# Graph attention in spans of 64 nodes: 128-edge slots and column halves

## What was changed

A chunk is 128 edges. The first edge stretch has one tile to a slot: 879 slots instead of 464, with the ring at 16 slots instead of 12. Attention cuts the nodes into 98 windows of 64; its 928 slots of one tile are worked in 464 pairs. Its tables are made between the node pass and the first edge stretch, after which `att` is cleared. A tile's message sum goes out as two halves of the columns, one in output partitions 0 to 63 and one in 64 to 127 of one bank; VectorE adds each tile separately. Queries are stored in DRAM and read back by SyncE into a ring of four windows. GpSimd keeps the eight heads of the first tile and ScalarE the eight of the second. The last stretch follows the new layout of `att`.

```diff
-CHUNK = 2 * P
+CHUNK = P
+WINDOW = P // 2
 RING = 4
-LONG = 12
+LONG = 16
...
+    POOL_HEADS = 8
...
 # first edge stretch: GpSimd, VectorE, TensorE
-                for t in range(2):
-                    pool.indirect_dma_start(
-                        out=xg_in[:, it.r, t, :], out_offset=None, in_=xg_dram,
...
+                pool.indirect_dma_start(
+                    out=xg_in[:, it.r, :], out_offset=None, in_=xg_dram,
...
-                    for t in range(2):
-                        last = nc.vector.tensor_scalar(onehot_w[:, it.r, t, :], column[:, :],
...
+                    nc.vector.tensor_scalar(onehot_w[:, it.r, :], column[:, :], slot_scalar(dst_in_block, it),
+                                            slot_scalar(weight_of, it), ALU.is_equal, ALU.mult).then_inc(onehot_w_ready, 1)
...
+                    nc.tensor.matmul(bank[:, it.r % 2, 0:P], xg_in[:, it.r, :], onehot_w[:, it.r, :],
+                                     start=True, stop=True).then_inc(summed, 1)
...
 # between the node pass and the first edge stretch, VectorE (TensorE has the matching sums)
+            count_passed(window_start)
+            find_later(window_halves, window_later_ready)
+            find_chunks(window_halves, window_counted, window_selects_ready)
...
+            nc.vector.memset(att[:, 0:NW * HALF - 6 * NS], 0.0).then_inc(windows_ready, 1)
...
 # attention, GpSimd
-                    nc.gpsimd.tensor_tensor(*message_of(it, 0), ALU.mult).then_inc(message0_ready, 1)
+                    nc.gpsimd.tensor_tensor(*message_of(it, 0, POOL_HEADS), ALU.mult).then_inc(message0_ready, 1)
...
 # attention, VectorE
+                def add_tile(t):
+                    window = slot_window(dve, ended, t)
+                    wait_tile(dve, att_summed, ended, t)
...
+                    to = att[:, bass.ds(window * HALF, HALF)]
+                    nc.vector.scalar_tensor_tensor(to, to, pair_scalar(same_window, ended, t), bank[:, 4 + t, 0:HALF],
+                                                   ALU.mult, ALU.add).then_inc(att_added, 1)
...
-                    for t in range(2):
-                        last = nc.vector.tensor_scalar(onehot[:, it.r, t, :], column[:, :],
-                                                       slot_column(dst_in_block, it, t), None, ALU.is_equal)
...
+                    nc.vector.tensor_tensor(onehot[:, it.r, :, :],
+                                            column[:, 0:WINDOW].unsqueeze(1).broadcast_to([P, 2, WINDOW]),
+                                            pair_columns(dst_in_window, it).unsqueeze(2).broadcast_to([P, 2, WINDOW]),
+                                            ALU.is_equal).then_inc(onehot_ready, 1)
...
 # attention, TensorE
-                    for half in range(2):
-                        for t in range(2):
-                            last = nc.tensor.matmul(bank[:, 4 + half, 0:HALF], onehot[:, it.r, t, :],
+                    for t in range(2):
+                        wait_tile(pe, att_added, it, t, back=1)
+                        for half in range(2):
+                            last = nc.tensor.matmul(bank[half * WINDOW:(half + 1) * WINDOW, 4 + t, 0:HALF],
+                                                    onehot[:, it.r, t, :],
                                                     message_at[:, it.r, t, half * HALF:(half + 1) * HALF],
-                                                    start=(t == 0), stop=(t == 1))
+                                                    start=True, stop=True)
...
+                    pe.wait_ge(q_loaded, windows[1] * 16 + 16)
...
+                        last = nc.tensor.matmul(bank[:, 2 * (it.r % 2) + t, :], onehotT[0:WINDOW, it.r % 2, t, :],
+                                                q_ring[0:WINDOW, bass.ds(windows[t] % QR * D, D)], start=True, stop=True)
```

More of the change, by code:

```diff
@@ L23, with run_steps @@
 CLIP = 5.0
-def run_steps(engine, count, ahead, behind, step, ring=RING):
-    first = -(-(behind + ring) // ring)
+def run_steps(engine, count, ahead, behind, step, ring=RING, peeled=None):
+    first = -(-(behind + ring) // ring) if peeled is None else peeled
     last = max(first, (count - 1 - ahead) // ring)
@@ L88, in build_program @@
     assert (NONE + 1) * CHUNK < 1 << 24 and NG * P * CHUNK < 1 << 24
-    assert HID == P and NS <= 512 and D == 512
+    assert HID == P and D == 512 and NW == -(-N // WINDOW)
     ctx = ExitStack()
@@ L109, in build_program, with __init__, take @@
                    for n in ("dst", "src", "weight")]
[L114 to L117, removed]
+        att = sb("att", [P, NW * HALF])
+        rows_of = sb("rows_of", [P, TS], i32)
+        dst_in_window = sb("dst_in_window", [P, TS])
+        same_window = sb("same_window", [P, TS])
+        window_of = sb("window_of", [1, TS], i32)
+        slots_through = sb("slots_through", [1, NW], i32)
         row_number = sb("row_number", [P, 1])
         out_of_order = sb("out_of_order", [1, 1], i32)
[L120 to L127, removed]
+        class TableCarver:
+            def __init__(self, at=0):
+                self.at = at
+            def take(self, *shape, dt=f32):
+                n = 1
+                for s in shape:
+                    n *= s
+                v = att[:, self.at:self.at + n]
+                self.at += n
+                assert self.at <= NW * HALF, "tables"
+                if dt != f32:
+                    v = v.bitcast(dt)
+                if len(shape) == 2:
+                    v = v.rearrange("p (a b) -> p a b", a=shape[0])
+                return v
+        c = TableCarver(NW * HALF - 6 * NS)
+        first_rows = c.take(NS, dt=i32)
+        dst_in_block = c.take(NS)
+        weight_of = c.take(NS)
+        same_block = c.take(NS)
+        finished = c.take(NS, dt=i32)
+        group_ends = c.take(NS, dt=i32)
         column = sb("column", [P, P])
@@ L197, in build_program, with halves @@
         recip_z = c.take(NB, HEADS)
[L198 to L215, removed]
+        mean_b = c.take(HD)
+        scale_b = c.take(HD)
+        gamma_b = c.take(HD)
+        beta_b = c.take(HD)
+        def halves(count, blocks):
+            half = -(-count // 2)
+            found = []
+            for low, high in ((0, half), (half, count)):
+                reach = range(max(0, low - blocks + 1) // P, min(NG - 1, (high - 1) // P) + 1)
+                assert high - low <= 512 and (reach[0] * P - 1 + blocks - 1 < low or reach[0] == 0)
+                found.append((low, high, reach))
+            return found
+        first_halves = halves(NS, NB)
+        window_halves = halves(TS, NW)
+        widest = max(high - low for low, high, reach in first_halves + window_halves)
+        groups = max(len(reach) for low, high, reach in first_halves + window_halves)
         c = TableCarver()
@@ L222, in build_program @@
         w_rows = c.take(NG, CHUNK)
[L223 to L226, removed]
+        slot_no = c.take(TS)
+        chunk_of = c.take(TS)
+        block_f = c.take(TS)
+        block_base = c.take(TS)
         chunk_no = c.take(NG)
         chunk_end = c.take(NG)
-        block_start = c.take(NB - 1)
-        passed = c.take(NG, NB - 1)
+        window_start = c.take(NW - 1)
+        window_no = c.take(NW)
+        passed = c.take(NG, NW - 1)
         blocks_passed = c.take(NG)
-        later = c.take(NG, NS)
-        selects = c.take(NG, NS)
         partition_no = c.take(1)
+        fall_count = c.take(1)
+        edge_in_chunk = c.take(1, CHUNK)
+        at = c.at
+        later = [c.take(groups, widest) for _ in range(2)]
+        selects = [c.take(groups, widest) for _ in range(2)]
+        assert c.at <= NW * HALF - 6 * NS
+        end_rows = TableCarver(at).take(4, NS)
+        assert 4 * NS <= 2 * groups * widest
+        c = TableCarver(at)
         next_raw = c.take(NG, CHUNK, dt=i32)
         falls = c.take(NG, CHUNK)
-        fall_count = c.take(1)
         rank = c.take(NG, CHUNK)
@@ L406, in used, with message_of, pair_columns, pair_scalar @@
             return tile
[L408 to L418, removed]
+        def message_of(it, t, heads):
+            to = message[:, it.r, t, 0:heads, :]
+            return (to[:, :, 0:DH], kv_in[:, it.r, t, D:D + heads * DH].rearrange("p (h d) -> p h d", h=heads),
+                    to[:, :, DH:DH + 1].broadcast_to([P, heads, DH]))
         def slot_scalar(table, it):
             return table[:, it.n:it.n + 1] if it.fixed else table[:, bass.ds(it.n, 1)]
+        def pair_columns(table, it):
+            return table[:, it.n * 2:it.n * 2 + 2] if it.fixed else table[:, bass.ds(it.n * 2, 2)]
+        def pair_scalar(table, it, t):
+            at = it.n * 2 + t
+            return table[:, at:at + 1] if it.fixed else table[:, bass.ds(at, 1)]
+        def wait_tile(engine, sem, it, t, back=0):
+            if not it.fixed or it.n >= back:
+                engine.wait_ge(sem, it.n * 2 + (t + 1 - 2 * back))
+        def both(t):
```

(104 more changed lines are left out.)

309 lines of the change are left out of this document (169 added, 140 removed).

## What the kernel has to compute

```python
h = relu(layernorm(x))
msg = (h @ W_gcn)[src] * edge_weight[:, None]            # 128 features
x = x + (segment_sum(msg, dst) + b_gcn) @ W_fc.T + b_fc
h = relu(layernorm(x))
Q, K, V = h @ Wq, h @ Wk, h @ Wv                         # 8 heads of 64
score = exp(clip(einsum('ehd,ehd->eh', K[src], Q[dst]) / 8, -5, 5))
attn = segment_sum(V[src] * score, dst) / (segment_sum(score, dst) + 1e-6)
h = h + attn
x = x + (h - mean(h, 0)) * rsqrt(var(h, 0) + 1e-5) * gamma + beta
```

## Baseline

| what | value |
|---|---|
| time, median of runs | 3595.61 us |
| span of the profiled execution | 3595.2 us |
| busy share | PE 84%, PEld 50%, DVE 77%, ACT 43%, POOL 69% |
| 340 to 1330 us (within the first edge stretch): busy of 990 us | PE 804.55, DVE 455.42, ACT 193.08, POOL 739.91; PE clock 0.89 |
| 1440 to 3330 us (attention): busy of 1890 us | PE 1776.80, DVE 1861.18, ACT 1175.90, POOL 1430.65; PE clock 1.00 |

### Profiler output for the unedited kernel

The page is one execution under the profiler, slowest core; times in us unless marked ns, Lnnn a source line. Parts: engine busy times, 40 slices in busy tenths (PEclk is TensorE's granted clock), DMA queues, the critical chain, the costliest instruction groups (busy, mean ns, idle before and its releaser), DMA issues. The chain is left out here.

```text
span 3595.2 us, 63602 instructions
## 1 busy us (share of the span) xinstructions
PE 3018.2 (84%) x10668; PEld 1813.3 (50%) x10669; DVE 2782.8 (77%) x4677; ACT 1554.8 (43%) x6063; POOL 2476.8 (69%) x2871
## 2 busy tenths in 40 slices
PE   5768878888878888999999999999999999999650
PEld 3644444444444444555555555555555555555220
DVE  5644444444444445999999999999999999999989
ACT  2511211211111213666666666666666666666130
POOL 0177777777777773777777777777777777777435
PEclk9878989888889899999999999999999999999985
DMA  4433333333333335777777777777777777777526
GB/s 127 129 90 109 112 101 108 111 102 105 109 101 106 111 102 164 253 252 247 251 247 252 252 247 250 248 252 252 246 251 247 252 252 247 250 247 253 180 82 207
DMA packets 231903, 674.36 MB, mean 188 GB/s; under 512 B 37058, under 2 KB 46014, under 8 KB 231676
## 3 DMA queue, kind: packets, MB, share of 16 engines
q0 software_dynamic: 163328, 547.48, 48.5%
q1 hardware_dynamic: 68348, 124.87, 10.5%
HBM read 604.80 MB, written 67.39 MB: 187 GB/s over the span
## 5 line engine op out<-in xcount | busy, mean ns | idle before, releaser
L625 POOL DMA_INDIRECT arena<-kv_rows,gather_rows x928 | 902.5, 973 | 505.3 <-issue 444.3
L613 POOL DMA_INDIRECT arena<-xg_rows,gather_rows x928 | 887.7, 957 | 451.6 <-issue 223.7
L1244 PE MATMUL bank<-arena 128*128 128x260 f32 x3712 | 927.7, 393 | 115.6 <-DVE att L1067 93.9
L756 ACT ACTIVATE arena<-arena 128x64 f32<-128x64 f32 x3712 | 982.0, 337 | 15.0
L1254 PE MATMUL bank<-att,arena 128*128 x1856 | 875.7, 594 | 2.6 <-ACT arena L766 2.6
L1244 PEld LDWEIGHTS bank<-arena 128*128 128x128 f32 x3712 | 667.1, 189 | 297.5 <-issue 162.1
L1009 DVE SCALAR_TENSOR_TENSOR arena<-arena,same_block,bank 128x128 f32<-128x128 f32 x464 | 159.8, 344 | 571.8 <-PE bank L1205 407.4
L1047 DVE TENSOR_REDUCE arena<-arena 128x16 f32<-128x1024 f32 x464 | 565.9, 1220 | 16.1
L1044 DVE TENSOR_TENSOR arena<-arena,bank 128x1024 f32<-128x1024 f32 x464 | 560.0, 1207 | 19.2 <-PE bank L1254 11.3
L1057 DVE TENSOR_SCALAR arena<-column,dst_in_block 128x128 f32<-128x128 f32 x928 | 551.8, 634 | 9.5 <-PE bank L1244 6.7
L1193 PE MATMUL bank<-arena 128*128 128x512 f32 x1176 | 543.0, 620 | 13.2 <-DVE arena L1002 6.4
(11 more groups left out here) (119 smaller groups left out, 1868.6 us busy)
## 6 DMA issues: line engine op xcount, KB each, us to landing
kv_rows<-arena SPq DMA_DIRECT2D x49, 512.0 KB
arena<-in_x_dram SPq DMA_DIRECT2D x96, 256.0 KB, 2.9
arena<-xg_rows,gather_rows POOLq DMA_INDIRECT x928
arena<-kv_rows,gather_rows POOLq DMA_INDIRECT x928, 5.2
x_rows<-arena SPq DMA_DIRECT2D x49, 256.0 KB, 3.2
h_rows<-arena SPq DMA_DIRECT2D x49, 256.0 KB, 3.6
arena<-h_rows SPq DMA_DIRECT2D x49, 256.0 KB, 2.7
arena<-x_rows SPq DMA_DIRECT2D x49, 256.0 KB, 3.0
```

Of the source, the lines that this page charges most:

```text
L613: pool.indirect_dma_start(out=xg_in[:, it.r, t, :], out_offset=None, in_=xg_dram, in_offset=bass.IndirectOffsetOnAxis(ap=gather_rows[:, it ...
L625: pool.indirect_dma_start(out=kv_in[:, it.r, t, :], out_offset=None, in_=kv_dram, in_offset=bass.IndirectOffsetOnAxis(ap=gather_rows[:, it ...
L756: last = nc.scalar.activation(message[:, it.r, 1, h, 0:DH], kv_in[:, it.r, 1, D + h * DH:D + (h + 1) * DH], ACT.Copy, scale=message[:, it. ...
L1244: last = nc.tensor.matmul(bank[:, 4 + half, 0:HALF], onehot[:, it.r, t, :], message_at[:, it.r, t, half * HALF:(half + 1) * HALF], start=( ...
```

## Forecast, written ahead of the run

GpSimd was taken to pace attention, and TensorE alternating with VectorE the first edge stretch. 3596 + 190 + 35 - 30 gave about 3790 us; predicted 3780 us, 8 in 10 between 3590 and 3920 us.

## Measured

The kernel now needs 25.1% more time.

The changed kernel takes 4496.49 us (median of two runs, 4477.14 and 4515.84) against 3595.61 us: 1.251 times the time before, 95% interval 1.2453 to 1.2568. The profiled execution took 4515.84 us, 919 us more in span than the one before.

A forecast was written before the change was run, and what follows sets the result against it.

The forecast's parts named there:

- The first edge stretch: First edge stretch: TensorE and VectorE alternating, not GpSimd's gathers, would set the pace; 190 us more.
- The step that failed: Attention: GpSimd keeps the pace with the same work, gains lie beside it; 0.0 to 0.15 us a pair, about 30 us less.
- The added slots: First edge stretch: 17.9 slots a block instead of 9.5, at about 0.55 us each, 1.8 us more a block.
- the added crossings: First edge stretch: 2.1 more crossings of a group of four slots in each block, 3.0 us more a block.
- 40 us of slack: First edge stretch: slack taken off the 230 us that slots and crossings add over 49 blocks.
- The tables: Before the first edge stretch: the extra table pass and the clearing before the gathers add about 35 us.

## Looking back

### Why the prediction was wrong

The direction was right, the size was not: 3780 us was forecast, up to 3920 us, and the kernel takes 4496 us.

- **The main cause: TensorE's clock in attention.** Attention went from 1944.6 to 2417.0 us, 472 of the 919 us. The new products use half of TensorE's array: query products over 64 rows, message sums and transposes over 64 columns. In that form the granted clock averaged 0.68 instead of 1.00, and in stretches at 0.50 (1.2 GHz) TensorE was busy without a gap, 10.00 of 10.00 us, and set the pair at 6.2 us. With nothing changed but zero rows that bring the query products to 128 rows, the clock was 1.00, attention took 1947.2 us and the kernel 4047.3 us. In five other runs with the half-filled products attention took 2338.9 to 2407.9 us, so the size of the loss varies, from 394 to 472 us.
- **The step that failed** was that attention would gain about 30 us, since GpSimd paces it, does the same work as before, and TensorE's lighter work lies beside. It lost 472 us. At the full clock the step was right about the pace: a pair took 4.14 us, as before, and with the clock at 1.00 attention came out within 3 us of before, though without the gain of 30 us. (GpSimd waited a little, which the forecast denied: 43.9 us for ScalarE and some 16 us for VectorE, of 1944.6 us.) What failed was taking TensorE's time from rows at one clock for a form of product that those rows don't hold. The lighter TensorE became the slow one.
- **What went with the low clock.** With filled query rows TensorE was busy for 77% of attention and kept the full clock. With the message sums filled to 128 columns instead and the query products left at 64 rows it was busy for 98% and kept it too, and the kernel took 4047.2 us. With either kind filled the clock stayed up here; with both half-filled it fell. The transposes kept 64 columns in both runs. Which property of the filled message sums did it, their columns or their longer time, stays open.
- **The first edge stretch: mechanism right, size wrong.** That 128-edge slots would make the chain of TensorE and VectorE the limit instead of the gathers was forecast, at 190 us; it measured 388 us (1196.3 to 1584.6). The gathers' wait for TensorE's slot products, 64.2 us before and 600.2 us after, shows the mechanism.
- **Its terms.** The added slots were put at 88 us (0.55 us a slot) and the added crossings, the search for a block's end after every four slots, at 147 us, less 40 us of slack. The two timelines give the 388 us whole, as time from each slot sum to the next. Ordinary steps within a group (under 1.3 us) went from 254, 207.4 us in all, to 555, 376.7 us: 169 us more, at a mean of 0.68 us, since one slot of each four took 0.84 us. Crossings without a block end went from 69, 143.4 us, to 173, 285.2 us: 142 us more. All other steps, nearly all of them waits at block ends, went from 845.4 to 922.7 us: 77 us more, which the forecast put at nothing. So slots and crossings, 235 us in the forecast, measured 311 us.
- **What was tested of them.** Doubling the number of crossings cost 0.88 us each in the changed kernel and 0.37 us in the kernel before. The clock, not forecast either, was 0.87 before and 0.70 after in this stretch. A filler product after each slot brought it to 0.91 and the stretch to 1507.3 us, 77 us less: 54 us of that at block ends and 24 us in ordinary steps, so most of what the block ends lost goes with the clock. A third PSUM bank, with the clock at 0.71, took off 55.5 us, 44 us of them in ordinary steps. Making VectorE's one-hot twice cost only 45 us.
- **The tables** were put at 35 us and measured 58 (first slot sum at 223.8 instead of 165.8 us): the selecting sums and the clearing of the node sums alone take 15.99 and 16.90 us in the timeline.
- With the clock held in attention the sum is 3596 + 388 + 58, about 4040 us: so the range would have been missed on the first stretch and the tables as well, by some 120 us.

### What to carry to other kernels

A matmul's time in the trace is its time at the clock that its own stretch was granted. Where a change makes products narrower in rows or columns, or takes work off TensorE, forecast with the low clock as a case of its own, and look at the granted clock by stretch before anything else; here zero rows, which left each product as long as it was at the full clock, gave 450 us back. Work done once per slot (a search for a block's end, a round between two engines) grows with the number of slots, and it costs more as soon as the engine that hid part of it no longer sets the pace: here 0.88 us a crossing instead of 0.37.

### What the runs showed of the hardware

In attention of the changed kernel the clock did not come back by work alone: between 3000 and 3020 us TensorE was busy for 20 of 20 us at 0.50, while with the query products filled to 128 rows 7.26 busy us of 10 went with 1.00. In the first edge stretch, where every product fills rows and columns, filler products took the clock from 0.70 to 0.91; why it had fallen there wasn't tested. The Trainium skill, TensorE: Matmul & The Clock Gate, section "Why this matters for your kernels", ties a fall of the clock in mid-kernel to idle gaps between bursts of matmuls. Here it differs: TensorE waits at most 1.2 us at a time in attention, and not at all between 3000 and 3020 us, and the clock fell all the same; with filled rows it waited up to 1.7 us and kept the full clock.

A query product over 64 rows takes as long as one over 128 (both 1.98 us for four instructions at the full clock). Two message sums that write output partitions 0 to 63 and 64 to 127 run together: the eight instructions take 1.10 us, against 1.92 us when both fill 128 columns. The Trainium skill, same page and section, says that products whose outputs lie in distinct column groups run at the same time, and that a product over few rows (32 there) takes the time of one over 128. By these two pairs of numbers, the traces agree.
